# A prologue by single token tiles: x in four transfers, the first gate slice in three, slot_init later

**Trace summary.** One profiled execution on the slowest core, in us unless ns is written; L12 is line 12 of the kernel. 1 busy time (PEld: TensorE's weight loads), 2 busy tenths in 40 slices (PEclk: granted clock), 3 DMA queues, 4 the chain that ended last, 5 costly groups with the idle time before them and its releaser, 6 DMA issues.

```text
span 1107.1 us, 15708 instructions; the slowest of 8 cores (1103.0 to 1107.1 us)
## 1 busy us (share of the span) xinstructions
PE 1076.9 (97%) x5509; PEld 483.4 (44%) x5509; DVE 642.3 (58%) x1130; ACT 457.0 (41%) x691; POOL 21.4 (2%) x41
## 2 busy tenths in 40 slices
PE   3999999999999999999999999999999999999997
PEld 1454443444444444444444444444444444444443
DVE  3776756677666766775767676747567323323323
ACT  4256473774684584555565563633233000000000
POOL 1010000000000000000000000000000000000000
PEclk9999999999999999999999999999999999999999
DMA  8992209413528427528050517385893999999995
GB/s 167 209 218 51 103 17 210 113 55 103 153 39 190 115 77 152 152 41 189 1 152 1 152 15 177 61 131 101 128 166 130 320 334 324 331 320 323 326 326 216
DMA packets 98423, 176.79 MB, mean 160 GB/s; under 512 B 62343, under 2 KB 66859, under 8 KB 92587
## 3 DMA queue, kind: packets, MB, share of 16 engines
q1 hardware_dynamic: 80907, 111.62, 36.0%
q0 software_dynamic: 8224, 30.63, 17.6%
q10 hardware_dynamic: 9216, 33.56, 7.4%
HBM read 143.49 MB, written 48.23 MB: 173 GB/s over the span
## 4 chain that ended last, share of the span: by engine, by line
PE 88%; DMA 6%; ACT 2%; DVEq 1%; DVE 1%; issue 1%; SPq 1%; ACTq 0%; POOLq 0%
PE ps L351 52%; PE ps L568 20%; PE ps L328 9%; DMA sb_wp<-wp_pk 3%; DMA sb_x_sl<-x 3%; PE ps L575 2%; PE ps L289 1%; ACT sb_xn_tm L904 1%; ACT L19 1%; PE ps L338 1%; PE ps L404 1%; SPq L113 0%; DVEq L684 0%; PE ps L370 0%; PE ps L485 0%
## 5 line engine op out<-in xcount | busy, mean ns | idle before, releaser
L351 PE MATMUL ps<-sb_xn_f,sb_wp 128*128 128x512 bf16 x3072 | 682.8, 380 | 4.5 <-DVE sb_b_sb L682 2.7
L351 PEld LDWEIGHTS ps<-sb_xn_f,sb_wp 128*128 128x128 bf16 x3072 | 298.5, 98 | 362.8 <-issue 11.9
L679 DVE SCALAR_TENSOR_TENSOR sb_a_sb<-sb_g_sb,sb_s_sb 128x512 f32<-128x512 f32 x128 | 88.6, 693 | 180.4 <-ACT sb_s_sb L944 175.3
L875 DVE TENSOR_TENSOR sb_xo<-ps,sb_xo 128x1024 f32<-128x1024 f32 x64 | 75.4, 1220 | 168.9 <-PE ps L575 168.9
L941 ACT ACTIVATE sb_g_sb<-ps,sb_cols 128x512 f32<-128x512 f32 x128 | 87.6, 685 | 193.0 <-PE ps L351 192.5
L689 DVE TENSOR_TENSOR_SCAN sb_ys<-sb_a_sb,sb_ys,sb_b_sb 128x512 bf16<-128x512 f32 x120 | 154.1, 1284 | 9.0
L944 ACT ACTIVATE sb_s_sb<-ps,sb_cols 128x512 f32<-128x512 f32 x128 | 87.5, 684 | 105.1 <-PE ps L351 104.4
L568 PE MATMUL ps<-sb_Wo,sb_yo 128*128 128x512 bf16 x576 | 127.4, 379 | 0.0
L19 ACT ACT_TABLE_LOAD x95 | 121.9, 1283 | 2.8 <-PEq L1054 1.1
L328 PE MATMUL ps<-sb_xn_f,sb_w1t 128*128 128x512 bf16 x512 | 120.9, 379 | 0.0
L605 DVE BATCH_NORM_STATS2 sb_cols<-sb_x_sl 128x6 f32<-128x512 f32 x128 | 81.1, 675 | 51.0 <-DMA sb_x_sl<-x 51.0
(11 more groups left out here) (149 smaller groups left out, 281.8 us busy)
## 6 DMA issues: line engine op xcount, KB each, us to landing
sb_x_sl<-x SPq DMA_DIRECT2D x32, 1024.0 KB, 9.8
sb_xo<-x SPq DMA_DIRECT2D x32, 1024.0 KB, 31.1
out<-sb_xo ACTq DMA_DIRECT2D x64, 512.0 KB, 10.7
ys_out<-sb_ys SPq DMA_DIRECT2D x14, 1024.0 KB, 11.8
sb_yo<-ys_out SPq DMA_DIRECT2D x9, 1024.0 KB, 34.7
sb_wp<-wp_pk POOLq DMA_DIRECT2D x8, 768.0 KB, 11.1
sb_cw<-Whh_pk POOLq DMA_DIRECT2D x6, 1024.0 KB, 17.2
sb_ys<-ys_out SPq DMA_DIRECT2D x5, 1024.0 KB, 40.3
```

The source lines that it names most:

```text
L351: mm = pe.matmul(W[w_bank(g)], t.wp[:, j].rearrange("p (c k m) -> p c k m", c=3, k=ND)[:, c, k], t.xn_f[:, ph % 3, k, :], start=(k == 0), ...
L679: ve.scalar_tensor_tensor(t.a_sb, t.g_sb[:, j % 2, :], -2.0, t.s2_sb[:, j % 2, :], ALU.mult, ALU.mult)
L875: ve.tensor_add(t.xo[n % NXB][:, i, :], t.pair[i], t.xo[n % NXB][:, i, :]).then_inc(sem["ve_add"], 1)
```

**Old kernel.**

- time, median of 3 (range): 1108.18 us (1107.2 to 1108.92)
- the profiled execution: time, span of its slowest core: 1108.62 us, 1107.1 us
- spans of the 8 cores: 1103.0 to 1107.1 us
- busy: PE, DVE, ACT: 1076.9, 642.3, 457.0 us
- first matmul of a gate group starts (slowest core): 23.16 us
- chain that ended last: PE 88%, DMA 6%, ACT 2%

**Task.**

```python
xn = layernorm(x)                               # [8192, 1024] per core
w, k, u = split(xn @ Wp + bp), xn @ Wu + bu     # 1024 channels each
s = gate * (s * tanh(k_t) + u_t) + (1 - gate) * s    # gate = sigmoid(w_t), scan over tokens
attn = ys @ Wo + bo
# second branch: routing of tokens to 64 slots
slot_mean = slot_init.mean(axis=0)
h = gelu(concat([xn, slot_mean]) @ w1 + b1)
logits = (h @ w2 + b2) / (abs(tau) + 0.1)       # top 8 -> softmax -> alpha
# slots: alpha^T xn, a GRU step from slot_init, attention among slots, projection
out = x + attn + alpha @ slot_values @ wo + bo
```

**Patch.** Each of the four token tiles of phase 0 gets a transfer, statistics, rstd and normalization of its own. The constants are issued behind the first two tiles. The first part (c = 0) of gate slice 0 is issued when tile 2 has landed, the other two and slice 1 when tile 3 has; each group of slice 0 waits for its own part. The load of slot_init for its transposes moves behind the gate weights, the transposes and the slot mean into phase 1. The bias rows and slot_init for the slots are issued behind x of phase 2. The constants of routing leave the way to the first gates. The same bytes are moved and the same arithmetic is done.

```diff
 def sync_program(sy, t, sem):
     def load_x(p):
         for h in range(2):
-            if p >= 1:
-                sy.wait_ge(sem["se_ln"], 4 * (p - 1) + 2 * h + 2)
+            sy.wait_ge(sem["se_ln"], 4 * (p - 1) + 2 * h + 2)
...
-    sy.dma_start(out=t.cpack, in_=t.i_cpack).then_inc(sem["ld_const"], 16)
-    load_x(0)
+    for i in range(TPT):
+        if i == 2:
+            sy.dma_start(out=t.cpack, in_=t.i_cpack).then_inc(sem["ld_const"], 16)
+        sy.dma_start(out=t.x_sl[:, i // 2, i % 2, :], in_=t.i_x[i * 128:(i + 1) * 128, :]).then_inc(
+            sem[f"ld_xt{i}"], 16)
     sy.wait_ge(sem["ld_wp1"], 16)
     load_x(1)
+    load_x(2)
     sy.dma_start(out=t.bias_s, in_=t.i_sel).then_inc(sem["ld_rows"], 16)
     sy.dma_start(out=t.s0_h[0:64, :], in_=t.i_slot[:, 0:512]).then_inc(sem["ld_rows"], 16)
     sy.dma_start(out=t.s0_h[64:128, :], in_=t.i_slot[:, 512:1024]).then_inc(sem["ld_rows"], 16)
-    load_x(2)
...
 def gpsimd_program(gp, t, sem):
-    gp.dma_start(out=t.s0_bf[0:64, :], in_=t.i_slot[:, 0:512]).then_inc(sem["ld_s0"], 16)
-    gp.dma_start(out=t.s0_bf[64:128, :], in_=t.i_slot[:, 512:1024]).then_inc(sem["ld_s0"], 16)
-    gp.wait_ge(sem["ld_x0"], 16)
-    for j in range(ND):
-        if j == 1:
-            gp.wait_ge(sem["ld_x1"], 16)
-        if j >= 2:
+    gp.wait_ge(sem["ld_xt2"], 16)
+    gp.dma_start(out=t.wp[:, 0, 0:1024], in_=t.i_wp_pk[:, 0:1024]).then_inc(sem["ld_wp0"], 16)
+    gp.wait_ge(sem["ld_xt3"], 16)
+    gp.dma_start(out=t.wp[:, 0, 1024:2048], in_=t.i_wp_pk[:, 1024:2048]).then_inc(
+        sem["ld_wp0k"], 16)
+    gp.dma_start(out=t.wp[:, 0, 2048:3072], in_=t.i_wp_pk[:, 2048:3072]).then_inc(
+        sem["ld_wp0u"], 16)
+    for j in range(1, ND):
+        if j == 2:
+            gp.wait_ge(sem["ld_wp0u"], 16)
+        if j >= 3:
             gp.wait_ge(sem[f"ld_wp{j - 2}"], 16)
         gp.dma_start(out=t.wp[:, j], in_=t.i_wp_pk[:, j * 3072:(j + 1) * 3072]).then_inc(
             sem[f"ld_wp{j}"], 16)
     gp.wait_ge(sem["ld_wp6"], 16)
+    gp.dma_start(out=t.s0_bf[0:64, :], in_=t.i_slot[:, 0:512]).then_inc(sem["ld_s0"], 16)
+    gp.dma_start(out=t.s0_bf[64:128, :], in_=t.i_slot[:, 512:1024]).then_inc(sem["ld_s0"], 16)
...
 # tensor_program
     def gate_group(ph, j, c):
         g = ph * 24 + 3 * j + c
-        if ph == 0 and c == 0:
+        if ph == 0 and j == 0:
+            pe.wait_ge(sem[("ld_wp0", "ld_wp0k", "ld_wp0u")[c]], 16)
+        elif ph == 0 and c == 0:
             pe.wait_ge(sem[f"ld_wp{j}"], 16)
...
         xn_transposes(0, i)
-    slot_init_T()
...
-                if ph == 1 and g == 2:
+                if ph == 1 and g == 0:
+                    slot_init_T()
+                if ph == 1 and g == 6:
                     slot_mean()
...
 # vector_program
-    for h in range(2):
-        stats(0, 2 * h)
-        stats(0, 2 * h + 1)
-        moments(0, 2 * h, 2 * h + 2)
-        if h == 0:
-            constants()
     for i in range(TPT):
-        xn_feature(0, i)
+        stats(0, i)
+        moments(0, i, i + 1)
+        if i >= 2:
+            xn_feature(0, i - 2)
+    gate_constants()
+    xn_feature(0, 2)
+    xn_feature(0, 3)
...
             recurrence(ph, j)
             if J == 0:
-                slot_mean()
+                routing_constants()
...
             if J == 8:
+                slot_mean()
+            if J == 10:
                 hidden_bias()
...
 # scalar_program
+    _load_tab(se, TAB_LNEXP)
+    for i in range(TPT):
+        rstd(0, i, i + 1)
+        normalize(0, i, i + 1)
     _load_tab(se, TAB_SIG)
     se.wait_ge(sem["ld_const"], 16)
     se.activation(t.invc, t.tau_b, AF.Abs).then_inc(sem["se_tau"], 1)
-    _load_tab(se, TAB_LNEXP)
-    for h in range(2):
-        rstd(0, 2 * h, 2 * h + 2)
-        normalize(0, 2 * h, 2 * h + 2)
-    _load_tab(se, TAB_SIG)
```

More of the change, by code:

```diff
@@ L67 @@
     ["ld_const", "ld_rows", "ld_w1t", "ld_w1s", "ld_w2", "ld_s0", "ld_bias"]
-    + [f"ld_wp{j}" for j in range(ND)]
+    + [f"ld_wp{j}" for j in range(ND)] + ["ld_wp0k", "ld_wp0u"]
+    + [f"ld_xt{i}" for i in range(TPT)]
     + ["ld_x0", "ld_x1", "ld_xf0", "ld_xf1", "ld_xf2", "st_ys0", "st_ys1"]
@@ L601, in stats @@
     def stats(q, i):
-        ve.wait_ge(sem[f"ld_x{i // 2}"], 16 * (q + 1))
+        if q == 0:
+            ve.wait_ge(sem[f"ld_xt{i}"], 16)
+        else:
+            ve.wait_ge(sem[f"ld_x{i // 2}"], 16 * q)
         for c in range(2):
@@ L611, in moments @@
         if q >= 1:
-            ve.wait_ge(sem["se_rs"], q + 1)
+            ve.wait_ge(sem["se_rs"], q + 3)
         ve.drain()
@@ L621, in xn_feature, with gate_constants, routing_constants @@
                        Xb[i % 2].rearrange("p (k n) -> p k n", k=ND)).then_inc(sem["ve_xnf"], 1)
-    def constants():
+    def gate_constants():
+        ve.wait_ge(sem["ld_const"], 16)
+        ve.tensor_scalar(t.bpk2, t.bpk2, -2.0, None, ALU.mult)
+        ve.tensor_scalar(t.bq_c, t.bq_c, DQS, None, ALU.mult).then_inc(sem["ve_pre"], 1)
+    def routing_constants():
         ve.wait_ge(sem["se_tau"], 1)
-        ve.wait_ge(sem["ld_const"], 16)
         ve.tensor_scalar(t.invc, t.invc, 0.1, None, ALU.add)
-        ve.tensor_scalar(t.bpk2, t.bpk2, -2.0, None, ALU.mult)
-        ve.tensor_scalar(t.bq_c, t.bq_c, DQS, None, ALU.mult)
         ve.drain()
@@ L631, in constants @@
         ve.drain()
-        ve.tensor_scalar(t.b2_b, t.b2_b, t.invc, None, ALU.mult).then_inc(sem["ve_pre"], 1)
+        ve.tensor_scalar(t.b2_b, t.b2_b, t.invc, None, ALU.mult)
     def slot_mean():
@@ L885, in rstd @@
     def rstd(q, i0, i1):
-        se.wait_ge(sem["ve_mom"], q + 2 if q >= 1 else i1 // 2)
+        se.wait_ge(sem["ve_mom"], q + 4 if q >= 1 else i1)
         if q >= 1:
```

**Effect.** The kernel needs nearly the same time, 0.26% more.

The changed kernel is slower: 1111.18 us (median of eight) against 1108.22 us, a ratio of 1.0026 with a 95% interval of 1.0016 to 1.0037. That is 3.0 us more, where a gain was predicted. Ratios, ranges and the medians of the experiments leave out the few executions in which one die ran over 1% longer at a lower clock; without the one of them here, at 1134.33 us, the changed kernel ranges from 1110.41 to 1111.44 us.

What follows compares the result with a forecast made beforehand. The prediction took the landing of gate slice 5 as the bound: about 2.0 us from the slot_init loads and half of 0.6 us idle DMA time, together 2.3 us, gave 1105.8 us, range 1103.6 to 1108.0.

Steps and rivals of the forecast that it cites:

- The gap between x and the weights: Between x and gate slice 1 the DMA idles 0.6 us; perhaps half is closed by issuing slice 0's first part early.
- The rival that the prediction named: DMA queues empty between last token and slices 0 and 1; slice 5 about 1.5 us late; 1109.7 us; chance 0.08.
- What bounds the prologue: In the prologue, PE starts 4 to 5 us earlier, mostly lost to waits; the landing of gate slice 5 counts.
- The slot loads: Two slot_init loads, 0.25 MB each, leave the way in front of gate slice 5: about 2.0 us.

**Why the prediction was wrong.**

The change was predicted to gain 2.3 us (1105.8 us; 1108.2 less 2.3 is 1105.9); it loses 3.0 us (1111.18 against 1108.22 us). The main cause is that the gate weights start later: their first issue was moved from the landing of half of x to that of three quarters, and the rest to that of all of it, so that the DMA engines stand idle between x and the weights. With slice 0 issued again on the landing of half of x, and all else of the change kept, the kernel takes 1108.9 us where the old one takes 1109.5 (ratio 0.9993, interval 0.9984 to 1.0002). With one edit to the old kernel, slice 0 issued only when all of x has landed, it takes 1112.5 us (1.0024, interval 1.0015 to 1.0033).

- **The gap between x and the weights: the step that failed.** The prediction said that of 0.6 us of idle DMA time perhaps half would be closed, since the first third of slice 0 goes out before the last tile lands. The opposite happened. Over 10 to 14 us the DMA share, in the mean of the cores, fell from 0.90 to 0.48, which is about 1.7 us more of idle time (0.42 x 4 us). On the slowest core tile 2 landed at 10.43 us, the share was 0.16 at 10.5 to 11 us, and the issue came at 11.04, when x had all but drained. The first weight bytes moved at 12.3, 1.3 us behind the issue and 1.9 us behind the landing that released it, and the engines stood still meanwhile. Before, slice 0 was issued at 10.0 and the landing of the rest of x released slice 1 only at 13.5 (means of the cores), so that the engines had work while the issue took effect.
  The Trainium skill, "DMA: Bandwidth & Descriptors", in its specifications, gives about 1 us to the first byte of a transfer issued from GpSimd. This trace is near that, with 1.3 us: issued at 11.04 us, moving from 12.3.

- **The rival that the prediction named** was this very mechanism, finer waits that leave the queues empty between the last token and slices 0 and 1. It was given a chance of 0.08 and 1.5 us. Slice 5 landed 2.1 us later (52.8 against 50.7 us, mean of the cores), and the latest core transposed phase 1, the end of the prologue, 2.6 us later.

- **What bounds the prologue.** The prediction held that an earlier start of PE comes back as waits, and that the landing of slice 5 is what counts. The first was right: PE's first gate matmul came 3.7 us earlier (19.13 against 22.82 us, mean of the cores), yet phase 1 was transposed 2.4 us later. The mean span of the eight cores grew by the same 2.4 us (1105.1 to 1107.5), so the rest of the kernel costs what it did. The second held nearly for five cores, on which PE waited for slice 5 and afterwards only 0.36 to 0.53 us for the normalized tiles of phase 1. On the other three, the slowest among them, the late slice 3 counted instead: on core 5 slice 5 had landed by 51.2 us and PE came to it only at 53.6. There the chain runs from slice 3, landed at 40.64, through its 24 matmuls and the normalization of phase 1 on DVE and ACT, for which PE waited 0.44 and 0.53 us at the end. That the late weights are behind either path is shown by issuing slice 0 early again: phase 1 is then transposed at 66.3 us, against 69.7 (means of the cores).

- **The slot loads: a term that did not show.** The 2.0 us for two loads of slot_init that leave the way were worked out from bytes alone. The load for the transposes, half of these bytes, moved by itself with the work that hangs on it, gives 1.0003 (0.9994 to 1.0011) where 1 us less was expected. The other load was not tried alone, but with both out of the way and the gap closed the kernel takes 0.9993 (0.9984 to 1.0002): a gain of 1.8 us at most, not the whole 2.3. Why the bytes are not felt stays open. With the one load moved, x lands sooner and slice 1 is issued at 12.4 instead of 13.5 us, but slice 0 still waits for half of x. The DMA share fell from 0.97 to 0.76 at 10 to 12 us and rose from 0.84 to 0.96 at 12 to 14 (means of the cores), only about 0.2 us more of idle time in all, which does not account for a microsecond.

- **The slow clock, a striking symptom and not the cause.** On core 5 the 4.52 us wait for slice 3 is followed by a granted clock of 0.50, and 24 matmuls that take 5.34 us at 1.00 take 7.77. On that core it did lengthen the way to the end. But core 1, only 0.2 us shorter (1109.4 against 1109.6 us), had to wait for slice 5 until 53.38 us whatever its clock. With 12 extra matmuls that keep PE busy before slice 3, the clock is 1.00 on every core from 35 to 50 us and the ratio is 1.0027, as without them (1.0026). PE then comes to slice 5 sooner and waits 2.34 us for it on the slowest core.

**What to carry to other kernels.**

Where a stage is bound by a stream of transfers, count a change by the idle time of the DMA engines and by the landing of the transfers that something waits for; here an earlier start of the consumer, by 3.5 us and with the gap closed, gained nothing that could be measured. Ask the chain of the changed kernel again which transfer that is: it had gone from slice 5 to slice 3 on the slowest core. A wait in front of a transfer must come free while the transfer before it still has more to run than it takes from a landing to the first bytes of what it releases, here 1.9 us (0.6 to the issue, 1.3 from there). And a striking symptom on the busiest engine, such as a halved clock, should be removed by itself before it is named the cause.

**What had not been expected of the hardware.**

In the changed kernel the granted clock fell below 1.00 on the six cores that waited 2.96 to 4.52 us for slice 3; the other two, which waited 1.84 us at most for any slice, stayed at 1.00. With the 12 extra matmuls one core waited 3.03 us for slice 2 and stayed at 1.00 too. When slice 0 was issued only after all of x had landed, the DMA engines stood at 0.00 for four half microseconds in a row on one core, from 13.0 to 15.0 us, with the issue at 13.74 and the first bytes at 15.1.
